# Cross attention of a decoder layer: probabilities in five blocks of 4 heads x 32 keys against a block-diagonal V, on one Trainium2 core

## Chip, core and metric

One core of a Trainium2 chip runs the whole program. TensorE (PE in the profile, with its weight loads as PEld) multiplies, VectorE (DVE), ScalarE (ACT) and GpSimd (POOL) do the rest, SyncE (SP) issues most DMAs. The metric is the device time of one execution in microseconds (us), less is better. Everything is float32.

## What is computed

A decoder layer over 2 x 1024 tokens of 256 features, in three stages: a Mamba block with an MLP, cross attention onto a context of 154 keys per batch, and a routed mixture of 12 experts.

```python
x = x + mamba_and_mlp(layernorm(x))
x = x + cross_attention(layernorm(x), ctx)      # the stage that is changed
x = x + experts(layernorm(x))                   # top 3 of 12 experts per token

# cross attention: 16 heads of 16 features, S = 1024 queries, 154 keys
Q = h @ Wq.T + bq;  K = ctx @ Wk.T + bk;  V = ctx @ Wv.T + bv
P = softmax(Q K^T / 4, masked keys at -3.4e38)  # per head
y = (P V) @ Wo.T + bo
```

## The kernel before

Tokens are cut into 16 tiles of 128, tiles into four groups of 4 (`NG`, `TG`). Each engine has its own program, written by hand in order, and waits on counting semaphores; nothing is scheduled by a planner. On each engine the work stands in the order in which it is written.

**Setting up K and V** (L1350 and L1356 on PE, L616 to L632 on DVE) comes between the Mamba stage and the MLP. K, features on partitions, is multiplied by `headmask` into `kbd`: for each batch eight copies of K side by side, each with only the 16 rows of one head left. V is kept as `vone`: 77 keys on partitions (the 154 keys in two halves, `KT`), for each head 16 features and a column of ones, whose product is the sum of the probabilities. Its bias is added in the eviction (L622). PE waits for the last V eviction (`v_flat`) before the first MLP matmul (L1368), since they use the same PSUM banks.

**The attention step.** A group has 16 steps `u`: token tile `u // 4`, four heads each. For step `u` PE writes scores for two heads per matmul, 128 rows against 308 columns of `kbd` (`att_scores`, L1452). DVE adds the mask (L747) and takes the maximum (L752), POOL subtracts it (`att_shift`, L1171), ACT takes exponentials (L1037). PE transposes the 128 x 77 pieces, two for each of four heads (`att_weights`, L1465), ACT copies all eight to SBUF (L1056), and PE multiplies each piece with 17 columns of `vone`, adding the halves up in PSUM (`att_values`, L1478). After the fourth step of a tile DVE divides (`att_normalise`), PE transposes and multiplies by `wo` (L1493, L1500), and DVE adds the result and the bias `bo` to the tokens (L769, L771). There are two buffers of scores, probabilities and transposed probabilities. On PE the order inside a step is: scores of step u+2, transposes of step u, value products of step u-1.

Into the steps of the groups 1 to 3 is woven the gate of the group before: its rows are normalised and transposed (L655, L1401), the expert logits are made (L1408), DVE picks three experts for each token, and from step 10 on POOL scatters the rows to the experts' slots in DRAM, two indirect DMAs a step (L1174). The queries of the next group are made at step 14 (L1440). Groups 1 and 2 run in a loop on every engine, groups 0 and 3 are written out.

Of the kernel before, what the change touches and what calls it, by code (L numbers as in the profile page):

```python
# [11 lines left out]
def build(nc, t):  # L12
# [8 lines left out]
    ds = bass.ds  # L21
# [19 lines left out]
    S2 = t["ctxT"].shape[2]  # L41
    KT = S2 // 2
# [11 lines left out]
    with ExitStack() as ctx:  # L54
# [3 lines left out]
        def sem(name):  # L58
# [9 lines left out]
        headmask = sb("headmask", [P, 8])  # L68
# [16 lines left out]
        kbd = sb("kbd", [P, KB, B, 8 * S2])  # L85
        vone = sb("vone", [P, 2, B, AH, DK + 1])
# [9 lines left out]
              "convw": 24, "convb": 24 + XB * TAPS}  # L96
# [33 lines left out]
        def cut(n):  # L130
# [18 lines left out]
        sc = [cut(4 * S2).rearrange("p (h n) -> p h n", h=4) for _ in range(2)]  # L149
        pr = [cut(4 * S2).rearrange("p (h n) -> p h n", h=4) for _ in range(2)]  # L150
        pT = [cut(8 * P).rearrange("p (h n) -> p h n", h=8) for _ in range(2)]
# [70 lines left out]
                    "b_nT_ps b_up_ps b_dn_ps k_ps v_ps c_nT_ps q_ps sc_ps pT_ps val_ps ctx_ps cxT_ps co_ps "  # L222
# [46 lines left out]
        def _(sp):  # L269
# [8 lines left out]
            for dst, src in prm:  # L278
# [6 lines left out]
            att += [(ctxT[:, :, :], t["ctxT"].rearrange("(k p) b s -> p k (b s)", p=P)),  # L285
                    (qmask_i[:, :, :], t["qmask"].rearrange("o (t p) s -> p (o t) s", p=P)),
# [3 lines left out]
            assert len(att) == 8  # L290
# [47 lines left out]
        def _(dve):  # L338
# [274 lines left out]
            dve.wait_ge(att_in, 8 * 16)  # L613
# [4 lines left out]
            for kt in range(2):  # L618
                for b in range(B):
                    u = kt * B + b  # L620
                    dve.wait_ge(S["v_ps"], u + 1 + 1)
                    TT(vone[0:KT, kt, b, :, 0:DK], ps[0:KT, 2 + u, 0:D].rearrange("p (h n) -> p h n", h=AH),  # L622
                       rowv[0:KT, RO["bv"]:RO["bv"] + D].rearrange("p (h n) -> p h n", h=AH), ALU.add).then_inc(S["v_flat"], 1)
            c(dve.memset(vone[:, :, :, :, DK:DK + 1], 1.0))
            dve.wait_ge(S["k_flat"], KB + 1)
            for k in range(KB):
                for b in range(B):
                    c(TT(kbd[:, k, b, :].rearrange("p (h s) -> p h s", h=8),
                         kTs[k][:, b * S2:(b + 1) * S2].unsqueeze(1).to_broadcast([P, 8, S2]),
                         over(headmask[:, :], S2), ALU.mult))  # L630
# [202 lines left out]
            with dve.Fori(1, NG - 1) as g:  # L833
                att_group(g, dve.snap(g + 1), dve.snap(g - 1))
# [91 lines left out]
        def _(act):  # L926
# [152 lines left out]
            with act.Fori(1, NG - 1) as g:  # L1079
                att_group(g, act.snap(g + 1), act.snap(g - 1))  # L1080
# [29 lines left out]
        def _(pool):  # L1110
# [57 lines left out]
            def att_shift(g, u):  # L1168
                s = u % 2
                pool.wait_ge(S["c_max"], 16 * g + u + 1 + 1)  # L1170
                TT(sc[s], sc[s], over(smx[s][:, :], S2), ALU.subtract).then_inc(S["c_sub"], 1)  # L1171
# [28 lines left out]
            with pool.Fori(1, NG - 1) as g:  # L1200
                att_group(g, pool.snap(g + 1), pool.snap(g - 1))
# [23 lines left out]
        def _(pe):  # L1225
# [120 lines left out]
            pe.wait_ge(att_in, 8 * 16)  # L1346
# [5 lines left out]
            for kt in range(2):  # L1352
                for b in range(B):
# [29 lines left out]
            pe.wait_ge(S["v_flat"], 2 * B + 1)  # L1383
# [59 lines left out]
            def att_scores(g, u):  # L1443
# [6 lines left out]
                for r in range(2):  # L1450
                    c0 = (4 * q + 2 * r) * S2
                    ins = mm(ps[:, 2 + 2 * s + r, 0:2 * S2], qT[:, k, j * P:(j + 1) * P],  # L1452
                             kbd[:, k, ds(g // GPB, 1), c0:c0 + 2 * S2].squeeze(1), start=True, stop=True)
                ins.then_inc(S["sc_ps"], 1)

            def att_weights(g, u):
# [94 lines left out]
            with pe.Fori(1, NG - 1) as g:  # L1551
                att_group(g, pe.snap(g + 1), pe.snap(g - 1))
# [103 lines left out]
```

## Time and profile before

| | us |
|---|---|
| median of 3 runs (lowest, highest) | 1294.52 (1286.71, 1300.12) |
| span of the profiled execution, first to last instruction | 1274.9 |
| PE busy | 1124.4 (88%) |
| PE weight loads | 897.0 (70%) |
| DVE busy | 553.0 (43%) |
| ACT busy | 470.2 (37%) |
| POOL busy | 319.4 (25%) |

The page lists no device time for the profiled execution alone; its span is 19.6 us below the median of the runs, which is what lies around the span. By the timeline the Mamba stage runs to 331 us, the MLP from 341 to 465, the attention from 465 to 803, a gap of gate work to 850, and the experts to the end. Busy PE is modelled: matmuls overlap, so the pitch from one group of matmuls to the next tells more than a duration.

### The profile page before, as it was taken

Reading aid. Unit: us, or ns where it says so; the run is one execution under the profiler, and the core shown is the slowest. Engines: PE = TensorE matmul, PEld = TensorE weight load, DVE = VectorE, ACT = ScalarE, POOL = GpSimd, SP = SyncE. Lnnn points to the kernel's source line nnn. Section 1 sums busy time; section 2 is a strip of 40 time slices with the busy share of each in tenths; the row PEclk is TensorE's granted clock in tenths of the full one; section 3 lists DMA queues with packets and bytes.
Section 4 is the critical chain, followed back from the end, with each engine's and each line's share of the span. In section 5 each row is a group of like instructions: output and inputs, shape, how many; then the busy total and the mean of one; then the engine's idle time right before and its main releaser. Section 6 shows DMA issues by size and latency. Waiting matters only on the chain.

```text
span 1274.9 us, 20449 instructions
## 1 busy us (share of the span) xinstructions
PE 1124.4 (88%) x6240; PEld 897.0 (70%) x6241; DVE 553.0 (43%) x1290; ACT 470.2 (37%) x891; POOL 319.4 (25%) x256
## 2 busy tenths in 40 slices
PE   0898878989799969999999999329999999999996
PEld 0454454545466648889889889329899899989995
DVE  6676757576723345456555465411211211211121
ACT  1534426353333214433333344114434343444342
POOL 0151413315000113223513326021221121112121
PEclk9998989889999989978968889559999999999998
DMA  8000000000000010000100101173443544444221
GB/s 288 0 1 0 0 0 0 0 0 0 0 1 0 1 70 1 1 17 10 44 16 19 49 2 53 41 215 86 123 108 78 134 108 108 104 104 108 38 34 30
DMA packets 51328, 63.46 MB, mean 50 GB/s; under 512 B 6240, under 2 KB 46048, under 8 KB 51296
## 3 DMA queue, kind: packets, MB, share of 16 engines
q1 hardware_dynamic: 39440, 47.57, 11.7%
q0 software_dynamic: 10224, 13.83, 6.3%
q10 hardware_dynamic: 1632, 1.65, 0.5%
q8 instruction: 18, 0.29, 0.1%
q14 instruction: 14, 0.11, 0.0%
HBM read 43.68 MB, written 19.35 MB: 49 GB/s over the span
## 4 chain that ended last, share of the span: by engine, by line
PE 58%; issue 12%; DVE 11%; DMA 8%; POOL 5%; ACT 4%; DVEq 0%; SPq 0%; POOLq 0%; ACTq 0%
PE ps L1595 11%; PE ps L1586 10%; PE ps L1478 6%; DMA out_x<-scr 6%; PE ps L1376 5%; PE ps L1368 4%; PE ps L1452 4%; DVE reg L427 3%; PE ps L1465 3%; POOL scr L1171 2%; DMA scr<-slots 2%; PE ps L1260 2%; PE ps L1313 1%; PE ps L1328 1%; PE ps L1248 1%
## 5 line engine op out<-in xcount | busy, mean ns | idle before, releaser
L1102 ACT ACTIVATE reg<-ps,bup 128x128 f32<-128x128 f32 x440 | 161.8, 368 | 240.7 <-PE ps L1586 210.6
L1586 PEld LDWEIGHTS ps<-scr,r 128*128 128x128 f32 x1760 | 206.7, 193 | 5.9 <-issue 3.2
L1595 PE MATMUL ps<-r,reg 128*128 128x256 f32 x880 | 208.6, 380 | 0.9 <-DVE scr L919 0.9
L1586 PE MATMUL ps<-scr,r 128*128 128x128 f32 x1760 | 207.5, 276 | 2.0 <-issue 2.0
L1595 PEld LDWEIGHTS ps<-r,reg 128*128 128x128 f32 x880 | 158.6, 190 | 18.2 <-DVE scr L919 1.0
L1217 POOL DMA_INDIRECT out_x<-scr x55 | 85.8, 1561 | 339.5 <-DVE scr L919 247.6
L1478 PEld LDWEIGHTS ps<-vone,scr 77*128 77x128 f32 x1024 | 130.2, 206 | 0.4
L1171 POOL TENSOR_TENSOR scr<-scr,smx 128x616 f32<-128x616 f32 x64 | 78.2, 1223 | 207.0 <-DVE smx L752 206.6
L1478 PE MATMUL ps<-vone,scr 77*128 77x17 f32 (+1 forms) x1024 | 128.7, 269 | 0.0
L890 DVE COPY scr<-ps 128x256 f32<-128x256 f32 x56 | 23.8, 425 | 234.2 <-PE ps L1567 234.2
L1056 ACT ACTIVATE scr<-ps 77x1024 f32<-77x1024 f32 x64 | 65.1, 1018 | 99.2 <-PE ps L1465 99.2
L1452 PE MATMUL ps<-kbd,scr 128*128 128x308 f32 (+1 forms) x256 | 95.5, 504 | 0.9 <-DVE scr L734 0.9
L1465 PEld LDWEIGHTS ps<-consts,scr 128*77 128x77 f32 x512 | 69.3, 166 | 24.0 <-issue 13.5
L1465 PE MATMUL ps<-consts,scr 128*77 128x128 f32 x512 | 76.2, 298 | 7.8 <-ACT scr L1056 4.6
L747 DVE TENSOR_TENSOR scr<-ps,mk 128x616 f32<-128x616 f32 x64 | 51.0, 797 | 49.0 <-PE ps L1452 33.5
L427 DVE SCALAR_TENSOR_TENSOR reg<-reg,colv 128x512 f32<-128x512 f32 (+1 forms) x72 | 64.1, 925 | 11.8 <-ACT reg L949 10.6
L916 DVE TENSOR_TENSOR scr<-ps,bdn 128x256 f32<-128x256 f32 x55 | 23.4, 425 | 104.5 <-POOLq L1221 55.3
L1037 ACT ACTIVATE scr<-scr 128x616 f32<-128x616 f32 x64 | 45.7, 715 | 61.4 <-POOL scr L1171 61.2
L1452 PEld LDWEIGHTS ps<-kbd,scr 128*128 128x128 f32 x256 | 53.1, 226 | 15.3 <-issue 7.2
L1125 POOL TENSOR_TENSOR scr<-consts,s_a 128x1024 f32<-128x1024 f32 x16 | 32.5, 2042 | 120.3 <-DVE s_a L463 120.3
L1376 PE MATMUL ps<-r,reg 128*128 128x256 f32 x256 | 59.2, 390 | 0.0
L1368 PE MATMUL ps<-nT,r 128*128 128x512 f32 x128 | 55.7, 593 | 2.8 <-DVE vone L622 2.8
(236 smaller groups left out, 1432.4 us busy)
## 6 DMA issues: line engine op xcount, KB each, us to landing
r<-in_Wup SPq DMA_DIRECT2D x12, 1024.0 KB, 5.3
r<-in_Wdown SPq DMA_DIRECT2D x12, 1024.0 KB, 8.2
scr<-slots SPq DMA_DIRECT2D x56, 134.5 KB, 2.1
X<-in_x SPq DMA_DIRECT2D x4, 512.0 KB, 5.3
out_x<-X SPq DMA_DIRECT2D x4, 512.0 KB, 2.9
slots<-scr ACTq DMA_DIRECT2D x6, 269.0 KB, 6.5
slots<-scr SPq DMA_DIRECT2D x6, 269.0 KB, 6.4
bdn<-in_bdown SPq DMA_DIRECT2D x12, 128.0 KB, 7.6
```

The source lines that it names most:

```text
L427: ins = STT(xbc[0:pp, k, :], pre[0:pp, k, w:w + GW], tap(k, w), xbc[0:pp, k, :], ALU.mult, ALU.add)
L1056: A(pT[u % 2][0:KT, :, :].rearrange("p (c h) n -> p c (h n)", c=2), ps[0:KT, 6:8, :], ACT.Copy).then_inc(S["pT_ready"], 1)
L1102: A(eT[:, m, :], bank(2 + m % 4, TW), ACT.Gelu, bias=bup[s][:, m:m + 1]).then_inc(S["d_gel"], 1)
L1171: TT(sc[s], sc[s], over(smx[s][:, :], S2), ALU.subtract).then_inc(S["c_sub"], 1)
L1217: pool.indirect_dma_start(t["out"], bass.IndirectOffsetOnAxis(ap=ytok[:, r:r + 1], axis=0), ysc[:, r, :], None, compute_op=ALU.add).then_i ...
L1368: ins = mm(bank(2 + m % 4), wfc[:, k, m * P:(m + 1) * P], nT[:, k, :], start=(k == 0), stop=(k == KB - 1))
L1376: ins = mm(ps[:, 6 + j % 2, 0:D], gT[:, m, j * P:(j + 1) * P], wproj[:, m, :], start=(m == 0), stop=(m == FB - 1))
L1452: ins = mm(ps[:, 2 + 2 * s + r, 0:2 * S2], qT[:, k, j * P:(j + 1) * P], kbd[:, k, ds(g // GPB, 1), c0:c0 + 2 * S2].squeeze(1), start=True, ...
L1465: ins = pe.transpose(ps[0:KT, 6 + w // 4, (w % 4) * P:(w % 4 + 1) * P], pr[s][:, h, kt * KT:(kt + 1) * KT], ident)
L1478: ins = mm(ps[:, 1, hh * (DK + 1):(hh + 1) * (DK + 1)], pT[s][0:KT, 2 * h + kt, :], vone[0:KT, kt, ds(g // GPB, 1), hh, :].squeeze(1), sta ...
L1586: ins = mm(bank(2 + m % 4, TW), wup[s][:, c, m * P:(m + 1) * P], xT[:, c, :], start=(c == 0), stop=(c == KB - 1))
L1595: ins = mm(ps[:, 6 + r, 0:D], eT[:, m, r * P:(r + 1) * P], wdn[s][:, m, :], start=(m == 0), stop=(m == HB - 1))
```

## The change

- Keys are cut into `KC` = 5 chunks of 32 (154 keys padded to 160). The probabilities of a step are written by ACT as five blocks, each of 4 heads x 32 keys, so that a transposed block has 128 partitions: five transposes of 128 columns take the place of eight of 77.
- `vone` becomes block-diagonal: for each chunk and each four heads 128 partitions (4 heads x the same 32 keys) by 68 columns, zero outside a head's own 17. A step's values are five matmuls of 68 columns, added up, instead of eight of 17. To get V four times on the partitions, the host gives the context once more with every chunk repeated four times (`ctxR`, a ninth load). `headmask` holds the masks; the padded keys of the last chunk are zero in `vone`, so the padded columns of `sc`, set to 0 once, add nothing.
- Scores contract only the 32 rows of the two heads that a matmul makes: `rows = 32 * (2q + r)` of `qT` and `kbd`; `kbd` shrinks from eight copies to two.
- The V bias leaves the V eviction. PE computes `bv @ Wo.T` once (two matmuls with `bv` repeated on 128 columns), DVE adds it to `bo`.
- The loops over the groups 1 and 2 are written out on all four engines.

```diff
@@ DVE, setting up
-            dve.wait_ge(att_in, 8 * 16)
+            dve.wait_ge(att_in, 9 * 16)
...
+            for i in range(2):
+                c(dve.memset(sc[i], 0.0))
+            for b in range(B):
+                for kc in range(KC):
+                    u = b * KC + kc
+                    own = headmask[:, 2:6] if kc < KC - 1 else headmask[:, 6:10]
                     dve.wait_ge(S["v_ps"], u + 1 + 1)
-                    TT(vone[0:KT, kt, b, :, 0:DK], ps[0:KT, 2 + u, 0:D].rearrange("p (h n) -> p h n", h=AH),
-                       rowv[0:KT, RO["bv"]:RO["bv"] + D].rearrange("p (h n) -> p h n", h=AH), ALU.add).then_inc(S["v_flat"], 1)
-            c(dve.memset(vone[:, :, :, :, DK:DK + 1], 1.0))
+                    TT(vone[:, b, kc, :, :, 0:DK], ps[:, 2 + u // 2, u % 2 * D:(u % 2 + 1) * D].rearrange("p (q h n) -> p q h n", q=4, h=4),
+                       own.unsqueeze(1).unsqueeze(3).to_broadcast([P, 4, 4, DK]), ALU.mult).then_inc(S["v_flat"], 1)
+                    c(dve.tensor_copy(vone[:, b, kc, :, :, DK], own.unsqueeze(1).to_broadcast([P, 4, 4])))
+            rbo = rowv[:, RO["bo"]:RO["bo"] + D]
+            dve.wait_ge(S["bo_ps"], 1 + 1)
+            TT(rbo, rbo, ps[:, 7, 0:D], ALU.add).then_inc(S["v_flat"], 1)
@@ ACT
-                A(pr[s], sc[s], ACT.Exp).then_inc(S["p_ready"], 1)
+                A(pr[s].rearrange("p c (h n) -> p h c n", h=4), sc[s].rearrange("p h (c n) -> p h c n", c=KC), ACT.Exp).then_inc(S["p_ready"], 1)
...
-                    A(pT[u % 2][0:KT, :, :].rearrange("p (c h) n -> p c (h n)", c=2), ps[0:KT, 6:8, :], ACT.Copy).then_inc(S["pT_ready"], 1)
+                    A(pT[u % 2].rearrange("p c n -> p (c n)"), ps[:, 6:8, :].rearrange("p c n -> p (c n)")[:, 0:KC * P], ACT.Copy).then_inc(S["pT_ready"], 1)
...
-            with act.Fori(1, NG - 1) as g:
-                att_group(g, act.snap(g + 1), act.snap(g - 1))
+            for g in range(1, NG - 1):
+                att_group(g, g + 1, g - 1)
@@ PE, setting up
-            for kt in range(2):
-                for b in range(B):
+            for b in range(B):
+                for kc in range(KC):
+                    u = b * KC + kc
                     for k in range(KB):
-                        c0 = b * S2 + kt * KT
-                        ins = mm(ps[0:KT, 2 + kt * B + b, 0:D], ctxT[:, k, c0:c0 + KT], wv[:, k, :], start=(k == 0), stop=(k == KB - 1))
+                        ins = mm(ps[:, 2 + u // 2, u % 2 * D:(u % 2 + 1) * D], ctxR[:, k, b, kc, :], wv[:, k, :], start=(k == 0), stop=(k == KB - 1))
                     ins.then_inc(S["v_ps"], 1)
+
+            for k in range(KB):
+                ins = mm(ps[:, 7, 0:D], col("bv", k).to_broadcast([P, P]), wo[:, k, :], start=(k == 0), stop=(k == KB - 1))
+            ins.then_inc(S["bo_ps"], 1)
...
-            pe.wait_ge(S["v_flat"], 2 * B + 1)
+            pe.wait_ge(S["v_flat"], KC * B + 1 + 1)
@@ PE, a step
                 for r in range(2):
-                    c0 = (4 * q + 2 * r) * S2
-                    ins = mm(ps[:, 2 + 2 * s + r, 0:2 * S2], qT[:, k, j * P:(j + 1) * P],
-                             kbd[:, k, ds(g // GPB, 1), c0:c0 + 2 * S2].squeeze(1), start=True, stop=True)
+
+                    rows = slice(32 * (2 * q + r), 32 * (2 * q + r + 1))
+                    ins = mm(ps[:, 2 + 2 * s + r, :].rearrange("p (h n) -> p h n", h=2)[:, :, 0:S2], qT[rows, k, j * P:(j + 1) * P],
+                             kbd[rows, k, g // GPB, :].rearrange("p (h n) -> p h n", h=2), start=True, stop=True)
...
-                for h in range(4):
-                    for kt in range(2):
-                        w = 2 * h + kt
-                        ins = pe.transpose(ps[0:KT, 6 + w // 4, (w % 4) * P:(w % 4 + 1) * P],
-                                           pr[s][:, h, kt * KT:(kt + 1) * KT], ident)
+                for kc in range(KC):
+                    ins = pe.transpose(ps[:, 6 + kc // 4, (kc % 4) * P:(kc % 4 + 1) * P], pr[s][:, kc, :], ident)
...
-                for h in range(4):
-                    hh = 4 * q + h
-                    for kt in range(2):
-                        ins = mm(ps[:, 1, hh * (DK + 1):(hh + 1) * (DK + 1)], pT[s][0:KT, 2 * h + kt, :],
-                                 vone[0:KT, kt, ds(g // GPB, 1), hh, :].squeeze(1), start=(kt == 0), stop=(kt == 1))
+                for kc in range(KC):
+                    ins = mm(ps[:, 1, 4 * q * (DK + 1):4 * (q + 1) * (DK + 1)], pT[s][:, kc, :],
+                             vone[:, g // GPB, kc, q, :, :].rearrange("p h n -> p (h n)"), start=(kc == 0), stop=(kc == KC - 1))
```

Two places show how the queues look now. First PE in group 0, steps 4 and 5, before (line, operation, out<-in, shape of the output, count; `consts` is the identity of a transpose, L1433 transposes the next group's tokens, L1493 and L1500 are a finished tile's output):

```order
L1478 MATMUL ps<-vone,scr 128x17 x8
L1433 MATMUL ps<-consts,nrm 128x128 x4
L1452 MATMUL ps<-kbd,scr 128x308 x2
L1465 MATMUL ps<-consts,scr 77x128 x8
L1478 MATMUL ps<-vone,scr 128x17 x8
L1493 MATMUL ps<-consts,scr 128x128 x2
```

and the same place in the changed kernel, with its own line numbers:

```order
L1489 MATMUL ps<-vone,scr 128x68 x5
L1448 MATMUL ps<-consts,nrm 128x128 x4
L1468 MATMUL ps<-kbd,scr 128x2x154 x2
L1479 MATMUL ps<-consts,scr 128x128 x5
L1489 MATMUL ps<-vone,scr 128x68 x5
L1504 MATMUL ps<-consts,scr 128x128 x2
```

The order of the pieces is the same; the counts fall from 8 to 5, and the shapes grow. Second DVE while K and V are set up, between the Mamba stage and the MLP, before (`scr` of L616 is K, `nT` the MLP's first input):

```order
L616 TENSOR_SCALAR scr<-ps,colv 128x308 x2
L568 TENSOR_SCALAR nT<-ps,colv 128x512 x2
L622 TENSOR_TENSOR vone<-ps,rowv 77x16x16 x4
L624 MEMSET vone 128x64
L628 TENSOR_TENSOR kbd<-scr,headmask 128x1232 x4
```

and after:

```order
L621 TENSOR_SCALAR scr<-ps,colv 128x308 x2
L573 TENSOR_SCALAR nT<-ps,colv 128x512 x2
L624 MEMSET scr 128x640 x2
L630 TENSOR_TENSOR vone<-ps,headmask 128x16x16
L632 COPY vone<-headmask 128x16
...
L635 TENSOR_TENSOR rowv<-rowv,ps 128x256
L639 TENSOR_TENSOR kbd<-scr,headmask 128x308 x4
```

Ten pairs of eviction and copy stand where four evictions stood, and the two memsets and the bias addition (L635) come ahead of the point for which PE waits.

## Rows read from the trace of the kernel before

**Rows 1.** The page: its head, and the granted clock in 40 equal slices

```profile
span 1274.9 us, 20449 instructions
...
PEclk9998989889999989978968889559999999999998
```

**Rows 2.** Stretch: length; busy (count) PE, PEld, DVE, ACT, POOL; clock; DMA; GB/s

```profile
331.00:341.40 10.40, 6.64 (x32) 4.74 (x33) 8.67 (x29) 1.49 (x2) 0.00 (x0) 1.00 0.00 0
...
484.90:540.00 55.10, 55.06 (x391) 48.81 (x392) 27.71 (x44) 23.33 (x29) 14.66 (x12) 0.97 0.01 1
540.00:568.10 28.10, 26.73 (x136) 22.25 (x135) 18.15 (x38) 10.58 (x14) 6.26 (x5) 0.71 0.06 20
568.10:610.40 42.30, 42.30 (x270) 38.60 (x270) 24.50 (x63) 14.53 (x19) 14.75 (x13) 0.83 0.04 14
610.40:627.50 17.10, 17.10 (x119) 14.41 (x118) 7.41 (x12) 6.62 (x8) 10.49 (x10) 1.00 0.19 66
627.50:653.40 25.90, 23.76 (x136) 20.35 (x135) 18.74 (x38) 10.58 (x14) 6.25 (x5) 0.82 0.06 20
653.40:700.60 47.20, 47.20 (x269) 42.61 (x269) 24.48 (x63) 14.51 (x19) 14.59 (x13) 0.74 0.03 12
700.60:717.80 17.20, 17.20 (x119) 14.45 (x118) 7.51 (x12) 6.61 (x8) 10.50 (x10) 1.00 0.19 64
717.80:743.40 25.60, 24.23 (x136) 19.90 (x135) 15.00 (x34) 10.58 (x14) 6.06 (x5) 0.80 0.06 21
743.40:781.00 37.60, 37.60 (x262) 34.40 (x261) 23.37 (x61) 14.71 (x19) 14.62 (x13) 0.91 0.05 16
```

**Rows 3.** Timeline of PE, one step of group 0 (start, us, engine, line)

```profile
506.56 1.04 PE L1465 MATMUL ps<-consts,scr 128*77 128x128 f32 x8
507.43 1.86 PE L1478 MATMUL ps<-vone,scr 77*128 77x17 f32 x16
509.14 1.28 PE L1452 MATMUL ps<-kbd,scr 128*128 128x308 f32 x4
510.26 0.27 PE L1465 MATMUL ps<-consts,scr 128*77 128x128 f32 x1
```

**Rows 4.** Timeline of PE in the Mamba stage: 64 rows amid 128

```profile
81.00 0.60 PE L1285 MATMUL ps<-consts,reg 128*128 128x128 f32 x4
81.53 0.48 PE L1288 MATMUL ps<-reg 64*128 64x128 f32 x2
81.85 0.22 PE L1289 MATMUL ps<-consts,reg 64*128 64x64 f32 x1
82.00 1.98 PE L1293 MATMUL ps<-scr,consts 128*128 128x512 f32 x4
83.82 0.38 PE L1322 MATMUL ps<-consts,scr 128*128 128x128 f32 x2
```

**Rows 5.** The chain that ended last, two pieces: start, us, what

```profile
77.45 1.93 PE ps L1313 x16
...
334.29 3.45 PE ps L1356 x16
```

**Rows 6.** Timeline of POOL in a scatter part

```profile
616.46 1.23 POOL L1171 TENSOR_TENSOR scr<-scr,smx 128x616 f32<-128x616 f32 x1
617.86 0.99 POOL L1174 DMA_INDIRECT slots<-scr  x1 [0.17 <-issue]
619.15 0.97 POOL L1174 DMA_INDIRECT slots<-scr  x1 [0.30 <-issue]
620.14 1.22 POOL L1171 TENSOR_TENSOR scr<-scr,smx 128x616 f32<-128x616 f32 x1
```

**Rows 7.** Timeline of PE: the first MLP matmuls, and their wait

```profile
341.40 4.12 PE L1368 MATMUL ps<-nT,r 128*128 128x512 f32 x9 [2.79 <-DVE vone L622]
```

**Rows 8.** Timeline of DVE: the evictions of V

```profile
339.66 1.40 DVE L622 TENSOR_TENSOR vone<-ps,rowv 77x256 f32<-77x256 f32 x4
```

**Rows 9.** Groups of DVE instructions: a memset (busy us, mean ns)

```profile
L402 DVE MEMSET scr<- 64x512 f32 x2 | 1.0, 485 | 0.5 <-DVE aneg L395 0.4
```

More of the change, by code:

```diff
@@ L40, in build @@
     AH, DK = 16, 16
-    S2 = t["ctxT"].shape[2]
-    KT = S2 // 2
+    S2 = t["kmask"].shape[1]
+    KR = 32
+    KC = t["ctxR"].shape[2]
+    SP = KC * KR
+    assert S2 <= SP
     E, _, H = t["Wup"].shape
@@ L148, in build @@
         qT = cut(KB * GW).rearrange("p (k n) -> p k n", k=KB)
-        sc = [cut(4 * S2).rearrange("p (h n) -> p h n", h=4) for _ in range(2)]
-        pr = [cut(4 * S2).rearrange("p (h n) -> p h n", h=4) for _ in range(2)]
-        pT = [cut(8 * P).rearrange("p (h n) -> p h n", h=8) for _ in range(2)]
+        sc = [cut(4 * SP).rearrange("p (h n) -> p h n", h=4) for _ in range(2)]
+        pr = [cut(KC * P).rearrange("p (c n) -> p c n", c=KC) for _ in range(2)]
+        pT = [cut(KC * P).rearrange("p (c n) -> p c n", c=KC) for _ in range(2)]
         cx = cut(D)
@@ L289, in _ @@
                 sp.dma_start(dst, src).then_inc(att_in, 16)
[L290 removed]
+            assert len(att) == 9
             sp.wait_ge(S["h_done"], NT + 1)
@@ L627, in _ @@
                 for b in range(B):
-                    c(TT(kbd[:, k, b, :].rearrange("p (h s) -> p h s", h=8),
-                         kTs[k][:, b * S2:(b + 1) * S2].unsqueeze(1).to_broadcast([P, 8, S2]),
-                         over(headmask[:, :], S2), ALU.mult))
+                    c(TT(kbd[:, k, b, :].rearrange("p (h s) -> p h s", h=2),
+                         kTs[k][:, b * S2:(b + 1) * S2].unsqueeze(1).to_broadcast([P, 2, S2]),
+                         over(headmask[:, 0:2], S2), ALU.mult))
             c(TS(qmask, qmask_i[:, :, :], 1, NEG, ALU.is_equal, ALU.mult))
@@ L1078, in _ @@
             att_group(0, 1, None)
-            with act.Fori(1, NG - 1) as g:
-                att_group(g, act.snap(g + 1), act.snap(g - 1))
+            for g in range(1, NG - 1):
+                att_group(g, g + 1, g - 1)
             att_group(NG - 1, None, NG - 2)
@@ L1170, in att_shift @@
                 pool.wait_ge(S["c_max"], 16 * g + u + 1 + 1)
-                TT(sc[s], sc[s], over(smx[s][:, :], S2), ALU.subtract).then_inc(S["c_sub"], 1)
+                TT(sc[s][:, :, 0:S2], sc[s][:, :, 0:S2], over(smx[s][:, :], S2), ALU.subtract).then_inc(S["c_sub"], 1)
             def scatter(j, r):
@@ L1199, in _ @@
             att_group(0, 1, None)
-            with pool.Fori(1, NG - 1) as g:
-                att_group(g, pool.snap(g + 1), pool.snap(g - 1))
+            for g in range(1, NG - 1):
+                att_group(g, g + 1, g - 1)
             att_group(NG - 1, None, NG - 2)
@@ L1550, in _ @@
             att_group(0, 1, None)
-            with pe.Fori(1, NG - 1) as g:
-                att_group(g, pe.snap(g + 1), pe.snap(g - 1))
+            for g in range(1, NG - 1):
+                att_group(g, g + 1, g - 1)
             att_group(NG - 1, None, NG - 2)
@@ L1623 @@
     blocks_b = [cb[k * P:(k + 1) * P] for k in range(4)] + [halves(cb[512:576]), halves(cb[576:640])]
+    S2 = g["ctx_1024"].shape[1]
+    chunks = -(-S2 // 32)
+    late = S2 - 32 * (chunks - 1)
+    own = (idx[:, None] // 32 == np.arange(4)[None, :])
+    headmask = np.concatenate([idx[:, None] // 16 % 2 == np.arange(2)[None, :], own,
+                               own & (idx[:, None] % 32 < late)], axis=1).astype(np.float32)
+    padded = np.pad(g["ctx_1024"], ((0, 0), (0, 32 * chunks - S2), (0, 0))).transpose(2, 0, 1)
+    ctxR = np.repeat(padded.reshape(256, 2, chunks, 1, 32), 4, axis=3).reshape(256, 2, chunks, P)
     arrays = {
@@ L1642 @@
         "Wq": xa["Wq"].T, "Wk": xa["Wk"].T, "Wv": xa["Wv"].T, "Wo": xa["Wo"].T,
-        "ctxT": g["ctx_1024"].transpose(2, 0, 1),
+        "ctxT": g["ctx_1024"].transpose(2, 0, 1), "ctxR": ctxR,
         "qmask": g["mask_1xSxS2_ik1"], "kmask": g["mask_BxS2_ik1"],
```

31 lines of the change are left out of this document (14 added, 17 removed).

## Prediction

> **What bounds the kernel now.** I read four views in this order: the page's clock row, the busy time by stretch, the timeline of TensorE (PE), and the timelines of the engines that feed it.
>
> The page's clock row [rows 1] has 40 slices of 31.9 us. It falls below 9 in slices 15, 18, 19 and 21 to 24, which lie in the cross attention, to 5 in slices 26 and 27, the gap before the experts, and to 8 in four slices of the first stage. So the stage that the change touches is the one in which the clock is least steady. The chip grants one of two levels, 1.2 or 2.4 GHz, so a mean of 0.83 over 42.3 us means (1 - 0.83) / 0.5 of it, 14.4 us, at the lower level.
>
> I call "step u" one pass of PE over four heads of one token tile: two score matmuls for step u+2, the transposes of step u, the value products of step u-1. There are 16 steps in a group, 4 groups. I cut the attention where a group of transposes starts: group 0 from its third step on (484.9 to 540.0), then in each of the groups 1 to 3 a *seam* (step 15 of the group before to step 3), a *gating part* (steps 3 to 11) and a *scatter part* (steps 11 to 15) [rows 2]. Three things are to be seen there. PE is busy without a gap in group 0 (55.06 of 55.10 us) and in the gating parts (42.30 of 42.30); VectorE (DVE) has 24.5 us of work in a gating part, ScalarE (ACT) 14.5. PE sets the pace. The clock is low only in seams and gating parts: 14.4, 24.5 and 6.8 us of the three gating parts, 16.3, 9.3 and 10.2 us of the seams, next to 3.3 us in group 0. And in the scatter parts GpSimd (POOL) is busy 10.5 of 17.1 us, more than its share anywhere else.
>
> **The change part by part.** *A step on PE at the upper level.* Every fp32 matmul is two passes, a transpose one. Now a step takes 3.70 us from transposes to transposes (506.56 to 510.26): transposes 0.87 (8), values 1.71 (16 passes), scores 1.12 (4 passes) [rows 3]. After it:
> - Transposes: 5 instead of 8, each 0.87 / 8 = 0.109: 0.54. They are wider (128 columns of weights for 77), but the identity that streams past has 128 columns as before; the four full-width transposes of [rows 4] show the same 0.11.
> - Values: 10 passes of 68 columns instead of 16 of 17. A pass now costs 1.71 / 16 = 0.107 though only 17 columns stream, so the weight load sets it; passes with 64 columns take 1.93 / 16 = 0.12 [rows 5]. I take 0.112: 1.12.
> - Scores: still four passes of 308 columns, 0.26 each, 1.04. Contracting 32 rows instead of 128 takes no column away. But a matmul on a part of the rows stands between matmuls on all rows. [Rows 4] show what this costs for 64 rows: four transposes of 0.109 from 81.00 would end at 81.44, the next begins at 81.53; its two passes take 0.32 until the third, not 0.22; behind it the 64-column transpose takes 0.15, not 0.05, and the four 512-column passes 1.82, where four of 0.43 are 1.72. That is 0.19 on the way in, 0.20 on the way out. Nothing of 32 rows is in the trace; the bounds are no switching price at all (1.04) and twice this one (1.82). I take the nearest row: 1.43.
>
> The step becomes 0.54 + 1.12 + 1.43 = 3.09, saving 0.61 (bounds 0.21 and 1.00).
>
> The Trainium skill ("TensorE: Matmul & The Clock Gate", Part 3) says that matmuls on different 32-row groups run at the same time in the array. No row here shows two of them. By it the step would be 2.83; it is the second rival below, and the sum here goes without it.
>
> *Group 0.* 13 steps, PE-bound at the upper level: 13 x 0.61 = -7.9.
>
> *Gating parts.* At the upper level alone PE's work would be 42.3 x 0.83, 47.2 x 0.74 and 37.6 x 0.91 = 35.1, 34.9 and 34.2 us. Less 24 steps x 0.61 = 14.6 leaves 89.6 in all. PE then comes near DVE's 24.5 us each, which is a chain with waits; in the seams, where such waits show today, PE stands idle 1.4 to 2.1 us (26.73 busy of 28.1, 23.76 of 25.9) [rows 2]. I add 2 us for each part: 95.6. For the clock I take half of today's 45.7 us at the lower level: value passes stream 68 columns instead of 17 in the same time, which speaks for fewer falls, and PE will wait more, which speaks for more. 22.9 us at half speed cost 11.4. So 107.0 for 127.1: -20.1. Bounds: no low time, -31.5; all of it, -8.7.
>
> *Seams.* 79.6 us in three. Twelve steps x 0.61 = 7.3 if PE's work counts alone; up to half of the 35.8 us of low time more, but a chain over DVE, POOL and ACT runs here that the change leaves as it is. I take -10 (bounds -5 and -16).
>
> *Scatter parts.* POOL's subtraction and the two indirect DMAs behind it follow each other without a gap from 616.46 to 620.14: 3.68 us a step [rows 6]. PE's 3.09 cannot show there. Four steps are at least 14.7 us; the first two parts take 17.1 and 17.2 [rows 2]; the third, where no next group is prepared, I leave as it is: -4.9 (bounds 0 and -7).
>
> *Setting up V.* Eight matmuls of 256 columns become 20, and two make the new output bias. The 16 passes of now take 3.45 us, 0.216 each [rows 5]; 28 more: +6.0. The DVE part is exposed as well, since PE waits for it before the first MLP matmul (2.79 us) [rows 7]. Now four evictions take 1.40 [rows 8]; then there are ten of that kind, 0.35 each, ten small copies, 0.1 each as an estimate between nothing and 0.35, the bias addition 0.35 and two memsets of 640 columns (0.49 for 512, so 0.6 each) [rows 9]: 6.0, so +4.6. Together +10.6. PE then waits some 7 us here; in the seams waits go with 9 to 16 us of low clock, so I take 6 us at the lower level, +3. Sum +13.6 (bounds +9 and +17).
>
> *At nothing.* ACT copies 640 columns for 1024 and takes 640 exponentials for 616; it is idle two thirds of a gating part [rows 2], which hides either sign. DVE's addition and maximum keep their 616 elements. The three smaller products for the masked K (308 elements for 1232) lie behind the point that PE waits for. The ninth load, 1.3 MB, is issued at the start; DMA is at 0.00 from 331 us on [rows 2], so it lands far ahead. The unrolled groups issue what the loop issued; PE had no idle time in the loop's gating part, so nothing is there to gain, and as straight code in group 0 none is lost.
>
> Sum: 13.6 - 7.9 - 20.1 - 10 - 4.9 = -29.3 against the span of 1274.9 us [rows 1]. The median of the runs is 1294.5, 19.6 above that span; I carry the difference over: **1265 us**.
>
> **The rivals.**
> 1. *The clock holds.* The denser value passes keep the upper level in gating parts and set-up: -11.4 and -3 more, and some 3 in the seams: 1248. For it: in group 0 it held at 0.97 with the thinner ones. Against: PE's waits in the seams stay.
> 2. *The two score matmuls of a step overlap.* They use different quarters of the rows and write different PSUM banks. The second pass of the first would run beside the first pass of the second: 0.26 less a step, over the 49 steps of group 0, seams and gating parts 12.7: 1252. For it: nothing in the program orders them. Against: no row shows it. The page named above states this mechanism.
> 3. *A wash.* Switching costs twice as much, the step saves 0.21, and the low time stays as it is: group 0 -2.7, gating parts about -7, seams -2.5, scatter parts -2.5, set-up +13.6: 1293. For it: the low stretches come back in every gating part.
> 4. *Slower.* Matmuls on a quarter of the rows and more waits keep the clock at its lower level through seams and gating parts. Gating parts then take 2 x 89.6 = 179 (+52). PE's work in the seams is 26.73 x 0.71 + 23.76 x 0.82 + 24.23 x 0.80 = 57.8, less 7.3, doubled 101 (+21). With the other terms +74: 1369. Each us of low time costs half a us, so it decides from about 59 us beyond the 23 that I assumed. Against: in group 0 the clock recovered and held.
>
> **How the numbers follow.** Forecast 0.38, clock holds 0.12, overlap 0.20, wash 0.18, slower 0.12. The range leaves out the slower case and the ends of the others: 1236 to 1297; the forecast's own is 1250 to 1281. A measurement of this kernel tells about 1% from no change, 1281.6 to 1307.5 here. Faster by over 1%: 0.32 of the forecast, rivals 1 and 2 and a little of 3: 0.67. Within 1%: 0.06 of the forecast and most of 3: 0.20. Slower: rival 4 and a little of 3: 0.13.
>
> **What would show it.** In the profile after: the score passes' place in a step 1.4 us long (1.2 with overlap); 0.11 for each transpose and value pass; plain steps of 3.1 us in group 0; POOL's 3.7 us pitch unchanged in scatter parts and PE now idle there; the first MLP matmul 10 to 14 us later than 341.4; some 20 to 25 us of low clock in the gating parts. If the seams and gating parts together do not shrink by at least 15 us, the forecast is wrong; if the clock is low in them for over 80 us, rival 4 is why.

## The result, and the profile after

The changed kernel takes 1323.89 us (median of 4 runs, 1315.94 to 1327.6), the kernel before 1290.62 beside it (4 runs, 1272.56 to 1300.12): a ratio of 1.0325, 95% interval 1.0235 to 1.0415. It is slower by some 3%; 1265 was forecast, and 1297 was the upper end of the range. Some runs of a kernel are a per cent or two longer at a lower granted clock (of the kernel before, those of 1295 us and more, at 0.90 to 0.91 where the others have 0.92 to 0.93), and the ratios are for the faster runs, so they need not be the quotients of the medians beside them.

First the page of the kernel after: head, TensorE's busy share, granted clock, each in 40 slices of 32.9 us (before: [rows 1]).

```profile
span 1314.2 us, 19049 instructions
...
PE   0898878889699969999999999509999999999996
...
PEclk9998989888999995665655655659999999999998
```

From the 16th to the 27th slice, 493 to 887 us, the clock row says 5 or 6, while PE is busy at 9 tenths or more in all but the last two of these. Before, seven slices of the attention were below 9, and 6 was the lowest.

Second the busy time by stretch, columns and cuts as in [rows 2]: group 0, then seam, gating part and scatter part three times.

```profile
500.90:561.20 60.30, 59.95 (x274) 46.45 (x275) 27.68 (x44) 19.15 (x29) 14.68 (x12) 0.62 0.00 1
561.20:585.10 23.90, 21.34 (x99) 15.23 (x98) 18.16 (x39) 9.42 (x14) 6.27 (x5) 0.64 0.07 22
585.10:633.10 48.00, 48.00 (x198) 38.38 (x196) 24.44 (x63) 12.17 (x19) 15.74 (x14) 0.50 0.05 17
633.10:653.70 20.60, 20.60 (x84) 15.50 (x83) 7.12 (x11) 5.30 (x8) 9.49 (x9) 0.60 0.12 44
653.70:678.00 24.30, 21.74 (x99) 15.46 (x98) 18.15 (x39) 9.41 (x14) 6.26 (x5) 0.63 0.07 22
678.00:723.10 45.10, 45.10 (x199) 35.87 (x197) 24.52 (x63) 12.18 (x19) 15.57 (x14) 0.54 0.05 16
723.10:743.10 20.00, 20.00 (x85) 15.19 (x84) 7.05 (x11) 5.30 (x8) 9.49 (x9) 0.62 0.14 49
743.10:765.90 22.80, 21.78 (x99) 15.58 (x98) 15.06 (x34) 9.42 (x14) 6.07 (x5) 0.62 0.07 24
765.90:812.20 46.30, 46.30 (x190) 37.11 (x188) 23.25 (x62) 12.17 (x19) 15.57 (x14) 0.50 0.05 17
```

In the first and the third gating part PE is busy without a gap (48.00 of 48.00, 46.30 of 46.30) at a clock of 0.50, the lower level throughout; the second has 0.54. So PE does not wait there; it works at half speed. Group 0 takes 60.3 us for 55.1, the gating parts 139.4 in all for 127.1, the scatter parts 20.6 and 20.0 for 17.1 and 17.2; only the seams are shorter, 71.0 for 79.6.

Third the timeline of PE (start, us), a step at the upper level and one at the lower (before: [rows 3]).

```profile
549.76 0.79 PE L1468 MATMUL ps<-kbd,scr 32*128 32x308 f32 x4
550.48 0.77 PE L1479 MATMUL ps<-consts,scr 128*128 128x128 f32 x5
551.08 1.23 PE L1489 MATMUL ps<-vone,scr 128*128 128x68 f32 x10
552.24 0.79 PE L1468 MATMUL ps<-kbd,scr 32*128 32x308 f32 x4
...
597.14 1.40 PE L1468 MATMUL ps<-kbd,scr 32*128 32x308 f32 x4
598.47 1.33 PE L1479 MATMUL ps<-consts,scr 128*128 128x128 f32 x5
599.59 2.24 PE L1489 MATMUL ps<-vone,scr 128*128 128x68 f32 x10
601.62 0.64 PE L1504 MATMUL ps<-consts,scr 128*128 128x128 f32 x2
```

From start to start a step is 0.72 + 0.60 + 1.16 = 2.48 us at the upper level, for 3.70 before: the change saves a third of PE's work. At the lower level the same three pieces are 1.33, 1.12 and 2.03, in all 4.5. Four passes of 308 columns in 0.72 us cannot stand one behind the other at 0.26 each: the two score matmuls run side by side.

Fourth the set-up, PE and DVE (before: [rows 7, 8]; there it begins with K at 332.0).

```profile
339.21 2.31 PE L1361 MATMUL ps<-ctxT,wk 128*128 128x308 f32 x8 [1.53 <-DVE HR L537]
341.36 8.80 PE L1367 MATMUL ps<-wv,ctxR 128*128 128x256 f32 x40
349.99 1.03 PE L1371 MATMUL ps<-wo,colv 128*128 128x256 f32 x4
350.85 1.04 PE L1247 MATMUL ps<-consts,nrm 128*128 128x128 f32 x8
359.06 3.78 PE L1383 MATMUL ps<-nT,r 128*128 128x512 f32 x4 [7.17 <-DVE rowv L635]
```

```profile
353.10 1.27 DVE L624 MEMSET scr<- 128x640 f32 x2
354.29 0.36 DVE L630 TENSOR_TENSOR vone<-ps,headmask 128x256 f32<-128x256 f32 x1
354.56 0.17 DVE L632 COPY vone<-headmask 128x16 f32<-128x16 f32 x1
```

From K to the first MLP matmul 19.9 us pass, 9.4 before; PE now waits 7.17 us for DVE.

Of the 39.3 us between the spans 10.4 lie in the set-up and 18.6 in the attention from the first query matmul to the last step (348.4 us for 329.8). The other 10 lie in stages that the change leaves alone: K starts 7.2 us later (at 339.2 for 332.0; in e2 and e3 below, whose first stage is that of before, it starts at 337.4 and 335.1), the MLP is 1 us shorter, and all behind the attention's last step takes 4 longer.

### The profile page after: what moved, and what is told of

Read it like the earlier page. It is cut to its first block, busy times and chain, and to the rows that moved or that the text cites. A ratio compares the mean times of both kernels' runs of the same rounds, so it can differ in the third digit from the quotient of the medians.

```text
span 1314.2 us, 19049 instructions
## 1 busy us (share of the span) xinstructions
PE 1149.6 (87%) x5692; PEld 883.7 (67%) x5693; DVE 551.2 (42%) x1308; ACT 450.5 (34%) x891; POOL 320.8 (24%) x256
## 4 chain that ended last, share of the span: by engine, by line
PE 65%; DVE 13%; DMA 7%; issue 7%; ACT 4%; POOL 2%; DVEq 0%; SPq 0%; POOLq 0%; ACTq 0%
PE ps L1606 11%; PE ps L1597 10%; PE ps L1489 8%; DMA out_x<-scr 5%; PE ps L1479 5%; PE ps L1468 4%; PE ps L1383 4%; PE ps L1391 4%; DVE reg L432 4%; PE ps L1511 2%; PE ps L1324 2%; PE ps L1339 2%; DMA scr<-slots 1%; PE ps L1271 1%; PE ps L1455 1%
## 5 line engine op out<-in xcount | busy, mean ns | idle before, releaser
L1489 PEld LDWEIGHTS ps<-vone,scr 128*128 128x128 f32 x640 | 129.1, 302 | 1.3 <-issue 1.3
L1489 PE MATMUL ps<-vone,scr 128*128 128x68 f32 x640 | 129.1, 380 | 0.0
L1067 ACT ACTIVATE scr<-ps 128x640 f32<-128x640 f32 x64 | 44.9, 701 | 137.8 <-PE ps L1479 137.7
L1479 PEld LDWEIGHTS ps<-consts,scr 128*128 128x128 f32 x320 | 56.6, 207 | 49.1 <-issue 24.7
L1479 PE MATMUL ps<-consts,scr 128*128 128x128 f32 x320 | 78.6, 406 | 5.1 <-ACT scr L1048 3.7
L1468 PE MATMUL ps<-kbd,scr 32*128 32x308 f32 x256 | 80.8, 730 | 1.9 <-DVE scr L758 0.9
L927 DVE TENSOR_TENSOR scr<-ps,bdn 128x256 f32<-128x256 f32 x55 | 23.4, 425 | 109.2 <-POOLq L1232 60.0
L1048 ACT ACTIVATE scr<-scr 128x640 f32<-128x640 f32 x64 | 46.9, 734 | 60.3 <-POOL scr L1182 60.2
L1185 POOL DMA_INDIRECT slots<-scr x48 | 47.2, 982 | 42.7 <-DVE scr L738 31.1
```

The costliest lines, as they stand in the source:

```text
L1468: ins = mm(ps[:, 2 + 2 * s + r, :].rearrange("p (h n) -> p h n", h=2)[:, :, 0:S2], qT[rows, k, j * P:(j + 1) * P], kbd[rows, k, g // GPB, ...
L1479: ins = pe.transpose(ps[:, 6 + kc // 4, (kc % 4) * P:(kc % 4 + 1) * P], pr[s][:, kc, :], ident)
L1489: ins = mm(ps[:, 1, 4 * q * (DK + 1):4 * (q + 1) * (DK + 1)], pT[s][:, kc, :], vone[:, g // GPB, kc, q, :, :].rearrange("p h n -> p (h n)" ...
```

## The experiments

The attention as a whole, from the first query matmul to the last step, before and after (columns as in [rows 2]):

```profile
465.00:794.80 329.80, 319.69 (x1995) 278.20 (x1996) 185.62 (x398) 126.58 (x161) 113.92 (x101) 0.87 0.08 27
481.60:830.00 348.40, 335.24 (x1434) 257.41 (x1435) 184.17 (x398) 107.32 (x161) 113.98 (x101) 0.57 0.07 26
```

The mean clock was 0.57 over 348.4 us, so (1 - 0.57) / 0.5 of it, 300 us, lay at the lower level; before 0.87 over 329.8, 86 us. The rivals on why: **R**, score matmuls on a part of the rows keep the clock low; **O**, it is their running side by side; **S**, it is the array's switching between matmuls on a part and on all of the rows; or something else in the change (block-diagonal values and wider transposes, V in the expectations; more waits of PE, W; written-out loops). One table for all runs, "low" worked out as above from the mean clock of the attention in the profiled run:

| kernel | us, median (lowest, highest) | before beside it, median (lowest) | attention, us | clock | low, us |
|---|---|---|---|---|---|
| before | 1290.62 (1272.56, 1300.12) | | 329.8 | 0.87 | 86 |
| after | 1323.89 (1315.94, 1327.6) | 1290.62 (1272.56) | 348.4 | 0.57 | 300 |
| e1 after, scores on 128 rows | 1243.39 (1234.29, 1246.68) | 1302.6 (1275.95) | 274.2 | 0.93 | 38 |
| e2 before, scores on 32 rows | 1427.57 (1422.39, 1428.46) | 1302.6 (1275.95) | 465.6 | 0.55 | 419 |
| e3 before, loops written out | 1278.65 (1272.25, 1287.36) | 1302.6 (1275.95) | 314.3 | 0.91 | 57 |
| e4 after, both scores on one row group | 1357.65 (1356.22, 1359.62) | 1302.6 (1275.95) | 390.4 | 0.59 | 320 |
| e5 after, scores on 64 rows | 1355.48 (1342.32, 1366.12) | 1275.62 (1267.56) | 374.1 | 0.63 | 277 |
| e6 after, one more 128-row matmul a step | 1304.85 (1286.81, 1310.78) | 1275.62 (1267.56) | 334.1 | 0.71 | 194 |
| e7 e1 with a tiny 32-row matmul a step | 1248.8 (1248.17, 1249.81) | 1275.62 (1267.56) | 284.7 | 0.94 | 34 |
| e8 e1 with the set-up reordered | 1229.93 (1219.75, 1232.55) | 1275.62 (1267.56) | 271.3 | 0.92 | 43 |
| e9 after, 12 more 128-row matmuls a group | 1302.41 (1301.79, 1304.08) | 1281.38 (1269.14) | 333.6 | 0.70 | 200 |
| e10 the same, 32 | 1337.98 (1333.59, 1340.33) | 1281.38 (1269.14) | 367.3 | 0.72 | 206 |
| e11 e9 with the gate's slots a step later | 1299.35 (1295.6, 1305.21) | 1285.43 (1275.0) | 333.4 | 0.71 | 193 |

**e1: undo the scores alone.** K is masked eight times again, everything else of the change stays (the repeated context is copied on the chip).

```diff
...
-rows = slice(32 * (2 * q + r), 32 * (2 * q + r + 1))
-ins = mm(ps[:, 2 + 2 * s + r, :].rearrange("p (h n) -> p h n", h=2)[:, :, 0:S2], qT[rows, k, j * P:(j + 1) * P],
-         kbd[rows, k, g // GPB, :].rearrange("p (h n) -> p h n", h=2), start=True, stop=True)
+c0 = (4 * q + 2 * r) * S2
+ins = mm(ps[:, 2 + 2 * s + r, :].rearrange("p (h n) -> p h n", h=2)[:, :, 0:S2], qT[:, k, j * P:(j + 1) * P],
+         kbd[:, k, g // GPB, c0:c0 + 2 * S2].rearrange("p (h n) -> p h n", h=2), start=True, stop=True)
...
```

> The changed kernel with the score matmuls contracting all 128 rows again (K in eight masked copies); the five-block probabilities, the block-diagonal V and the folded bias stay. To make room, the fourfold context is copied on the chip by ScalarE instead of loaded, and buffers of the first stage share memory with the masked K. Theory R (score passes on 32 of 128 rows leave most of the array unused, and so the clock stays at its lower level) and theory O (the two score matmuls now run at the same time, so PE streams for a smaller share of a step): the clock in the cross attention is at its lower level for under 90 us, and the time is 1235 to 1265 us. Theory V (the wide transposes and the block-diagonal values lower the clock): over 200 us at the lower level, 1320 us or more. Theory W (PE waits more, and so the clock falls): about as V.

Measured 1243.39 us, 80 below the kernel after and 33 below the fastest run of the kernel before beside it (1275.95; the six others took 1300.77 to 1308.27). Its stretches around group 0 and the first gating part, cut where the clock changes:

```profile
497.60:504.40 6.80, 5.97 (x23) 5.10 (x24) 4.37 (x14) 3.79 (x7) 1.43 (x2) 0.50 0.00 0
504.40:569.30 64.90, 57.07 (x374) 47.34 (x373) 47.25 (x84) 30.36 (x46) 22.26 (x18) 1.00 0.03 9
569.30:586.40 17.10, 16.81 (x69) 15.21 (x69) 7.57 (x26) 3.23 (x6) 2.43 (x2) 0.50 0.00 1
```

and the kernel after, cut the same way:

```profile
489.20:547.20 58.00, 53.64 (x215) 41.58 (x215) 28.61 (x52) 21.47 (x30) 15.85 (x13) 0.50 0.00 1
547.20:567.70 20.50, 19.13 (x125) 14.18 (x125) 13.11 (x23) 6.90 (x11) 4.86 (x4) 1.00 0.00 1
567.70:649.60 81.90, 80.36 (x318) 61.99 (x317) 43.16 (x100) 24.47 (x38) 30.29 (x27) 0.50 0.08 27
```

In both the clock falls where the group begins and again in the seam. With 128 rows it is back after 6.8 and 17.1 us; with 32 rows after 58.0 and 81.9. So the scores are the cause, and neither the values nor the transposes, which e1 keeps.

**e2 and e3: the scores alone in the kernel before, and its loops alone.** e2 writes out the loops, as the kernel after does, and contracts 32 rows as in the section on the change; e3 only writes out the loops. The loops of PE, and the same on the three other engines:

```diff
-with pe.Fori(1, NG - 1) as g:
-    att_group(g, pe.snap(g + 1), pe.snap(g - 1))
+for g in range(1, NG - 1):
+    att_group(g, g + 1, g - 1)
...
```

> The kernel before with the loops written out and only the scores changed to 32 rows; transposes and values as before. R and O: over 200 us at the lower level in the cross attention; a step then is about 6.5 us, so the time is 1340 to 1400 us. V: at the lower level for under 100 us, 1270 to 1290 us. W: as V, since PE waits no more than before.

> The kernel before with the loops over the groups 1 and 2 written out on all four engines, nothing else. All theories: within 0.5% of before, some 85 to 95 us at the lower level in the cross attention. If the written-out code itself costs (instructions that arrive late), over 1310 us.

e2 took 1427.57, beyond the expected end of 1400; its low stretches are longer than any of the kernel after, with PE busy nearly throughout:

```profile
479.20:578.20 99.00, 96.91 (x399) 80.56 (x400) 34.39 (x63) 30.23 (x37) 18.38 (x15) 0.50 0.00 1
588.40:697.60 109.20, 108.73 (x446) 89.38 (x446) 45.66 (x104) 29.57 (x39) 31.47 (x28) 0.50 0.06 21
```

At three of the four places where the clock comes back in the attention of e2, at 578.2, 697.6 and 817.2 us, PE is at the queries of the next group, eight matmuls in a row over all 128 rows with no scores between them (the fourth rise, at 854.6, lasts 3.4 us; in the kernel after it is so at two of four, 649.6 and 738.4):

```profile
574.39 5.47 PE L1440 MATMUL ps<-nT,wq 128*128 128x512 f32 x8
...
694.33 5.24 PE L1440 MATMUL ps<-nT,wq 128*128 128x512 f32 x8
...
814.25 5.01 PE L1440 MATMUL ps<-nT,wq 128*128 128x512 f32 x8
```

e3 took 1278.65 (1272.25 to 1287.36) for 1302.6 (1275.95 to 1308.27) beside it: the loops cost nothing; whether they gain is left open, since the runs overlap.

**e4: no two scores side by side.** Both score matmuls of a step take the same 32 rows (the heads are permuted in the weights).

```diff
-rows = slice(32 * (2 * q + r), 32 * (2 * q + r + 1))
+rows = slice(32 * (u % 4), 32 * (u % 4 + 1))
...
```

> The changed kernel with the heads of a step chosen so that both score matmuls use the same 32 rows (one from each half of the features; the weights are permuted to match). They can then not run at the same time: four score passes in a row, some 1.0 us instead of 0.5 at the upper level. R: the clock stays at its lower level for over 200 us, 1325 to 1370 us. O: under 120 us at the lower level, 1255 to 1290 us. V and W: over 200 us.

1357.65 us, low 320 us. O falls: without the overlap the clock is as low, and the time is 34 us longer. The scores of a step of e4 at the upper level:

```profile
847.97 1.30 PE L1468 MATMUL ps<-kbd,scr 32*128 32x308 f32 x4
849.20 0.77 PE L1479 MATMUL ps<-consts,scr 128*128 128x128 f32 x5
```

1.23 us for the 0.72 of the kernel after: the overlap is worth 0.51, two whole passes. The Trainium skill ("TensorE: Matmul & The Clock Gate", Part 3) says that matmuls on different 32-row groups run at the same time. The trace agrees: 0.72 us on two groups, 1.23 on one. The Trainium skill ("TensorE: Matmul & The Clock Gate", "Why this matters for your kernels") says that a matmul on 32 rows alone takes as long as one on 128. The traces come near it: 1.23 us here, where PE also switches, and 1.09 for the same place in e1.

**e5: 64 rows, e6: more work on all rows.** e5 takes four heads' rows for each score matmul (K masked four times). e6 adds one unused matmul a step:

```diff
+mm(ps[:, 2 + 2 * s, 0:D], wo[:, 0, 0:P], wo[:, 1, :], start=True, stop=True)
 for r in range(2):
```

> The changed kernel with score matmuls that contract 64 rows (K in four masked copies), both of a step on the same 64 rows, so that they follow each other. The switch between part of the rows and all rows stays. Theory R (the level follows how many rows the score passes use): the lower level for clearly less than the 298 us of the changed kernel and the 321 us with both matmuls on one 32-row group, between 60 and 220 us, and 1265 to 1325 us. Theory S (it is the switch between parts of the rows and all rows that lowers the clock): 280 us or more at the lower level, 1335 us or more.

> The changed kernel with one more matmul a step, 128 rows against 256 columns of constant weights, written to the score bank just ahead of the scores that overwrite it: 0.43 us more work a step at the upper level, nothing used of it. R: the clock comes up, under 150 us at the lower level, and the kernel with more work is faster than the changed one, 1250 to 1300 us. S: the level stays as it is, a step at the lower level grows from 4.6 to 5.5 us, 1360 to 1385 us.

e5 took 1355.48, ratio 1.0626 (1.0495 to 1.0757), low 277 us: nearly S's case (280 us or more), not the middle that R gave. Half of the rows is about as bad as a quarter. e6 does more work than the kernel after and is not slower for it: ratio to before 1.0146 (1.0033 to 1.026) against 1.0325 (1.0235 to 1.0415), low 194 us for 300 (in a profiled run of 1307.97 us, 21 above its fastest). The direction is R's; it gave back less than R said. Neither R nor S fitted both, so the switch was tried by itself.

**e7: switch, but keep the scores on 128 rows.** In e1, ahead of each step's scores:

```diff
+if r == 0:
+    mm(ps[:, 2 + 2 * s, 0:16], qT[0:32, k, j * P:(j + 1) * P], kbd[0:32, k, g // GPB, 0:16], start=True, stop=True)
```

> The kernel with 128-row scores (1243 us) with one more tiny matmul a step, 32 rows against 16 columns, ahead of the scores, so that the array is switched to 32 rows and back as in the changed kernel. R: the lower level stays under 90 us, the switches and two passes cost some 0.4 us a step where PE sets the pace, 1245 to 1270 us. S: over 200 us at the lower level, 1320 us or more.

1248.8 us, ratio 0.9792 (0.9724 to 0.986), low 34 us. S falls, for a switch as short as this one. The switch costs time, 3.2 us a plain step for e1's 2.7, but not the clock:

```profile
499.70:506.50 6.80, 6.80 (x28) 5.82 (x27) 3.54 (x5) 2.15 (x3) 1.40 (x2) 0.50 0.01 2
506.50:562.60 56.10, 55.63 (x346) 45.15 (x345) 33.51 (x63) 23.44 (x36) 16.93 (x14) 1.00 0.03 10
```

**e8: the best of it.** e1, with the MLP's turn between the V matmuls of the two batches (DVE's part of the first batch then runs beside PE's second) and the memsets behind the masked K.

```diff
...
+if u == KC:
+    pe.wait_ge(S["k_flat"], KB + 1)
+    turn_group("b_n", "b_nT_ps", 0)
...
```

> The kernel with 128-row scores with its set-up in another order: PE turns the first MLP group between the V matmuls of the two batches, so that VectorE evicts the first while PE makes the second, and the two memsets stand behind the masked K. The first MLP matmul, 19.9 us behind the first K matmul in the 128-row kernel, comes 12 to 14 us behind it, and the time is 5 to 8 us less than that kernel's 1243.

1229.93 us, ratio 0.9615 (0.9536 to 0.9694), faster than both kernels. PE in the set-up:

```profile
343.06 4.48 PE L1378 MATMUL ps<-wv,scr 128*128 128x256 f32 x20
347.37 1.04 PE L1253 MATMUL ps<-consts,nrm 128*128 128x128 f32 x8
348.25 4.48 PE L1378 MATMUL ps<-wv,scr 128*128 128x256 f32 x20
...
354.49 1.98 PE L1394 MATMUL ps<-nT,r 128*128 128x512 f32 x4 [0.90 <-DVE rowv L632]
```

The wait of 7.17 us is 0.90, and K to MLP takes 13.6 us for 19.9.

**e9 and e10: pull down, or hold down?** The kernel after had 20.5 us at the upper level with steps of 32 rows. Two theories: **H**, such steps only keep the clock from rising once something let it fall; **P**, they pull it down. So once a group, ahead of the scores of step 6, a burst of matmuls on all rows:

```diff
+if u == 6:
+    for _ in range(12):
+        mm(ps[:, 2 + 2 * s, 0:D], wo[:, 0, 0:P], wo[:, 1, :], start=True, stop=True)
```

> The kernel after, with 12 additional matmuls over all 128 rows (256 columns each, result not used) ahead of the scores of step 6 in each of the four groups, once per group. They are 0.43 us each at the upper level, 0.86 at the lower: 5.2 to 10.3 us a group. Theory H (steps with 32-row scores do not pull the clock down, they only keep it from rising once a seam has let it fall): the burst raises the clock and it stays up until the next seam, as it did from 547.2 to 567.7 us in the kernel after. Low time in the attention falls from 296 us to under 150, and the time to 1240 to 1290 us. Theory P (such steps pull the clock down by themselves): it falls again within some 10 us of the burst; low time stays above 240 us, the time 1320 to 1365 us.

> The same with 32 additional matmuls per group, 13.8 us a group at the upper level, 27.5 at the lower, in case 12 are too few to raise the clock. Theory H: low time under 170 us, the clock up from the end of the burst to the next seam, the time 1280 to 1320 us. Theory P: the clock is up in the burst and falls within some 10 us behind it; low time above 220 us, the time 1350 to 1400 us.

1302.41 and 1337.98, low 200 and 206 us. The clock rose inside each of the eight bursts. Behind the first of e9 it stayed up for 51.2 us of 32-row steps, to the next seam; behind the one in a gating part it fell again soon:

```profile
515.10:566.30 51.20, 47.83 (x325) 35.92 (x323) 32.93 (x63) 22.26 (x35) 15.81 (x13) 1.00 0.03 11
566.30:586.80 20.50, 17.77 (x70) 15.62 (x71) 11.36 (x31) 3.94 (x6) 3.84 (x3) 0.50 0.00 1
586.80:603.80 17.00, 15.48 (x110) 12.30 (x108) 12.13 (x27) 5.18 (x9) 3.65 (x3) 1.00 0.00 1
603.80:638.00 34.20, 34.20 (x130) 25.65 (x131) 15.74 (x28) 9.81 (x15) 20.42 (x19) 0.50 0.14 49
```

Ahead of the fall at 603.8 stands, on PE's timeline of e9, the only wait between the burst and the fall:

```profile
602.74 0.39 PE L1431 MATMUL ps<-scr,consts 128*128 128x12 f32 x2 [1.52 <-DVE X L782]
```

The six gating parts of e9 and e10 all have this wait, 1.4 to 1.5 us, and the fall 1 to 3 us behind it. So 32-row steps at the upper level held it for 51.2 us (H, in group 0), but H's times missed; the faster steps bring a wait that the gating parts of the kernel after, with PE busy 48.00 of 48.00 us, do not have. Both times lie between H's range and P's.

**e11: move that wait.** The gate's slot matmuls one step later on PE and DVE.

```diff
-if u == 7:
+if u == 8:
     pe.wait_ge(S["c_out"], TG * g + 1 + 1)
     gate_slots(gated)
```

> The kernel of e9 (12 additional matmuls per group), with the gate's four slot matmuls one step later (behind step 8 instead of 7 on PE, and on DVE the part that reads them at step 9). In all six gating parts of e9 and e10 PE waits 1.4 to 1.5 us once, for DVE ahead of these matmuls, and the clock falls 1 to 3 us later. Theory H with the wait as what lets the clock fall: in e11 that wait is gone or under 0.5 us, the clock stays up past step 8 to the scatter part or the seam; low time in each gating part under 20 us where e9 had 27 to 29, under 170 us in the attention, the time 1270 to 1292 us. If the fall has nothing to do with the wait, the clock falls at the same place, low time stays at 190 us or more and the time at 1298 to 1308 us.

1299.35 us, low 193. The wait did not go: in the first two gating parts PE now waits one step later, and longer, on DVE's reading of the slots.

```profile
606.59 1.09 PE L1448 MATMUL ps<-consts,nrm 128*128 128x128 f32 x4 [2.36 <-DVE scr L733]
```

The clock fell at 606.2, in that wait, 17.6 us behind the burst (its scores follow at 588.59); in e9 it was 14.2 (589.64 to 603.8). In the second part the same wait ends at 698.14 and the clock falls at 698.4; in the third a wait of 1.79 us, for ACT, ends at 786.95 and the clock falls at 787.1. The time and the low time are those expected for the case in which wait and fall have nothing to do with each other, but no wait was removed, so they do not decide; the places speak for the link and do not show it. A gating part without any such wait was not tried.

## Why the prediction was wrong

**What failed** is the step on the clock: "For the clock I take half of today's 45.7 us at the lower level" in the gating parts, and group 0 "PE-bound at the upper level". The gating parts had 136 us of low time (48 x 1.00, 45.1 x 0.92, 46.3 x 1.00), group 0 46 of 60.3 us. Rival 4 named the mechanism and had 0.12. Its counter-argument, that "in group 0 the clock recovered and held", is where the reading went wrong: that recovery came with scores on 128 rows, the very matmuls that the change removes, and in e2, the kernel before with 32 rows and written-out loops, group 0 was low for 99.0 us. I took it for a property of the place. And rival 4 put part of the blame on waits; in the gating parts PE had no gap, and e1 and e2 turn the effect off and on by the rows of the scores. The sign set for rival 4 came: seams and gating parts took 210.4 us together for 206.7, with 188 us at the lower level, where over 80 was to mean rival 4.

The step was also mis-sized, in the other direction. At the upper level it is 2.48 us, not 3.09: the scores' place is 0.72 (predicted 1.43), since both passes overlap (0.51; rival 2 had one pass, 0.26) and switching costs less. e4 gives it: its plain step, without overlap, takes 3.0 us for e1's 2.7, so 0.3 for both ways, predicted 0.39. Transposes 0.60 and values 1.16 for 0.54 and 1.12. Rival 4's time of 1369 was too long for the same reason: it doubled 89.6 us to 179 for the gating parts, which took 139.4.

Term by term:
- Setting up V, predicted +13.6: measured +10.4. PE's part, 8.63 + 0.86 us for 3.45, is the +6.0 of the working; DVE's memsets took 1.27 and a pair 0.41 (0.6 each and 0.45 were taken). The 3 us for the clock did not come: the only low time there, from 356.1 us to 359.06, lies in PE's wait for DVE.
- Group 0, -7.9: +5.2. Gating parts, -20.1: +12.3.
- Seams, -10: -8.6, near in part by luck, since their low time was to shrink from 35.8 us and grew to some 52, at a clock of 0.62 to 0.64; their chain over DVE, POOL and ACT sets most of the length. In e1, at 0.97, two of them still take 23.2 and 23.3 us.
- Scatter parts, -4.9: the first two together +6.3, as PE's step at the lower level, 4.5 us, is longer than POOL's 3.7. In e1, with the clock at 1.00, they take 15.1 and 15.2 us, as the 14.7 of the working has it.
- At nothing, the written-out loops: e3 agrees. ACT's and DVE's widths did not show in the gating parts, where ACT was busy 12.17 of 48.00 us and PE never waited.
- The base: the 19.6 us taken over from the median do not lie around the span. In every run after the prediction a run's time is 1.7 to 2.3 us above its span (1315.94 for 1314.2), so the profiled run of before took some 1277 us, and the rest is the difference between it and longer runs. Less the 29.3, that run would have given some 1248, by estimate.

With the clock given back (e1) the attention takes 274.2 us for 329.8, 55.6 less, where the forecast's four terms for it add up to 42.9; the whole kernel is 33 us below the fastest run of before beside it. So the saving in work was there, and the rows of the scores turned it into a loss.

## What to carry to other kernels

In these runs a matmul's row count was also a price on the clock: where a kernel contracts 32 or 64 rows to save masking or memory, look at the granted clock of the stretch, not only at the passes saved, and if PE is busy without a gap at 0.50, try its 128 rows again, with zeros, as e1 did. Ask of each recovery of the clock in the profile of before which matmuls were running in it, and whether the change removes them. And after a step becomes faster, look for the wait that it uncovers: in e9 to e11 the clock fell in or right behind one, though that the wait was the reason is not shown.

## What the runs showed of the hardware that was not expected

- PE was busy 108.73 of 109.20 us (e2) and the clock 0.50 all the while. With scores on 32 rows the low stretches shown of the kernel after and of e2 last 58.0 to 109.2 us; with the same sums and zeros on the other rows (e1) the clock was back after 6.8 and 17.1. In e2 three of the four rises lie within eight matmuls in a row over all 128 rows.
- Once up, the clock can stay up under 32-row steps, 51.2 us in group 0 of e9: the same work ran at either level, by what came before it.
- Waits of 1.4 to 2.4 us stood ahead of the falls in the gating parts of e9, e10 and e11. Not every fall has one: in e2 the fall at 588.4 has no gap over 0.3 us in the 12 us ahead of it. What lets the clock fall there stays open, and so does how the time to the rise depends on the share of rows between 64 and 128.
